# An attention kernel on one core: output products ahead of the P turns, the add of y ahead of the first pT_lo

## The chip, the cores and the metric

The kernel runs on one core of a Trainium2 chip (trn2), as one program in one launch. The metric is the device time of that launch in microseconds (us), as the median of several runs. The engines are TensorE (PE for its matmuls, PEld for its weight loads), VectorE (DVE), ScalarE (ACT), GpSimd (POOL) and SyncE (SP), which here issues nearly all DMAs.

## What is computed

x is 8 sequences of 128 tokens by 512. Two layers are added to it, each a conditioning step with a feed-forward network behind it:

```python
x = x + L0_ffn(L0_cond(x, weight, adapter_ids))        # adapter matmul, then base + gated LoRA
x = x + L1_ffn(L1_cond(x, Wq, Wk, Wv, Wo, ...))        # attention, then top-16-of-64 gated experts
```

The change lies in L1_cond, attention with a paged cache. With 32 query heads, 8 key/value heads of 128 elements, 512 cached keys and the 128 own ones:

```python
q, k, v = x @ Wq.T, x @ Wk.T, x @ Wv.T
q, k = rope(rmsnorm(q) * wq), rope(rmsnorm(k) * wk)
k_all, v_all = concat([k_cache[table], k]), concat([v_cache[table], v])   # 640 keys
P = softmax(q @ k_all.T / sqrt(128) + mask)
y = (P @ v_all) @ Wo.T
```

All is float32. The kernel gets this precision from operands split into a high and a low part in a faster format (names with _hi and _lo) and three products: hi x hi, hi x lo, lo x hi.

## The kernel before

Three stages follow each other: `layer0`, `attention`, `layer1_ffn`. Attention is a sequence of 64 units, unit u being one key/value head (u // 8) with its four query heads, for one sequence (u % 8). The projections and turns of unit 0 stand in front of it; unit 0 is "first", unit 63 "last", and a loop of two bodies (even and odd parity of the buffers) runs the 62 between. Each engine has its own list of instructions, written out by hand in its own `unit`, and semaphores tie the lists together. Nothing reorders them: an instruction that waits holds all that stand behind it on its engine.

PE's list (`unit`, L822) for unit u: the scores of heads 0 and 1 (L794, into `bank`), project_kv of unit u+1 (L758), scores of heads 2 and 3, project_q of u+1 (L766, 12 matmuls), a wait for the four exponentials (s_ex, L831), then the turns of P, `p_turn(u, k)` (L811), four 128x128 transposes for each of five key tiles k. `output(u-1)` (L805, 12 matmuls into b_y) multiplies the attention result of the unit before with Wo; it waits for s_ol, POOL's low part of oT. It stands between P turns 1 and 2. Behind P turn 3 comes a wait for the values (s_vs) and `pv(u, par, 0)` (L818, three matmuls that wait for s_ptl, DVE's pT_lo of that tile), P turn 4, `turn(u+1)` (L770: the cached keys into b_y, then krot_a at L779 behind a wait for DVE's krot_a, then rot_a at L782), and pv of tiles 1 to 4. The next unit's scores wait for qT_lo (s_qkl).

ACT's list: four exponentials (L889, each with a read of its sum), with oT_hi of the unit before (L884) behind the second; the squares of the next unit's k and q with their sums (`own`, L863 to L867); pT_hi of the five tiles (L880), each waiting for its P turn; the high parts of the turned keys and queries.

DVE's list (`unit`, L967): for each head the scores plus mask with their maximum (L973) and the bias (L979), and behind the first two heads out_norm(u-1) (L1010), which multiplies with `bc`, the reciprocal denominators that SP writes to memory and reads back broadcast (L698, L704). Then the reciprocal (L992), rotate_q(u+1) (L922 to L924), pT_lo 0 (L955), rotate_k and finish_k of u+1 (L932 to L944, the last of which adds krot_a and krot_b, both in SBUF), add_y(u-1) (L962, which adds b_y to yacc once output is done), pT_lo 1 to 4, and the low parts of the turned keys and queries (L948 to L951, the last is qT_lo).

POOL's list: oT_lo of the unit before (L1064), the norms of u+1 behind ACT's squares (L1046 to L1050), the add of rotate_q (L1054), one chunk of weights for the next group of heads split into w_hi (L1040) and w_lo (L1042, both inputs in SBUF; the profile names them wg_hi and wg_lo), and the cached values split in the same way (L1058, L1060).

SP's list for a unit: x of unit u+2, the page numbers, 8 of the 16 page loads (L66), the reciprocals out (L698), the mask, 4 loads, the broadcast in (L704), 4 loads, one chunk of weights (L694).

Of the kernel before, what the change touches and what calls it, by code (L numbers as in the profile page):

```python
# [593 lines left out]
def attention(nc, t, dram, keep):  # L594

    with ExitStack() as ctx:
# [6 lines left out]
        def sem(name):  # L603
            return ctx.enter_context(nc.semaphore(name))
# [58 lines left out]
        s_ex = sem("s_ex")  # L663
# [78 lines left out]
        def _(pe):  # L742
# [19 lines left out]
            def project_q(u, par):  # L762

                at = ((u // B) % 2) * WCOLS
                for m, (a, w, k) in enumerate(terms3):
                    mm = PE.matmul(b_q[:, :], xT[:, par, a, k], w[:, bass.ds(at + GQ * k, GQ)],  # L766
                                   start=(m == 0), stop=(m == len(terms3) - 1))
                mm.then_inc(s_qp, 1)
# [40 lines left out]
            def p_turn(u, k):  # L809
                for h in range(REP):  # L810
                    mm = PE.transpose(bank[(k % 4) // 2][:, 512 * (k % 2) + 128 * h:512 * (k % 2) + 128 * h + 128],  # L811
                                      P[:, h, 128 * k:128 * k + 128], ident[:, :])
                mm.then_inc(s_pt, 1)
# [8 lines left out]
            def unit(u, par, n):  # L822

                pe.wait_ge(s_qkl, 3 * u + 3)
                scores(u, (0, 1))
                if n != "last":
                    project_kv(u + 1, 1 - par)
                scores(u, (2, 3))
                if n != "last":
                    project_q(u + 1, 1 - par)  # L830
                pe.wait_ge(s_ex, 4 * u + 4)  # L831
                p_turn(u, 0)
                p_turn(u, 1)
                if n != "first":
                    output(u - 1)
                p_turn(u, 2)
                p_turn(u, 3)
                pe.wait_ge(s_vs, u + 1)
                pv(u, par, 0)
                p_turn(u, 4)  # L840
                if n != "last":
                    turn(u + 1, 1 - par)
                for k in range(1, KTILES):
                    pv(u, par, k)
# [64 lines left out]
        @block.vector  # L909
        def _(dve):  # L910
            V = nc.vector
            def tab(at, n, j, lo, hi, reps):
                a = rope[:, bass.ds(at, 1), n, j, lo:hi]
                return a.to_broadcast([128, reps, hi - lo]) if reps > 1 else a

            def rotate_q(u):

                at = u % B
                dve.wait_ge(s_sq, 5 * u + 5)
                q = b_q[:, :].rearrange("p (h d) -> p h d", h=REP)  # L920

                V.tensor_tensor(rot_a[:, :, :], q, tab(at, 0, 0, 0, HD, REP), ALU.mult).then_inc(s_rq, 1)  # L922
                V.tensor_tensor(rot_b[:, :, 0:64], q[:, :, 64:128], tab(at, 0, 1, 0, 64, REP), ALU.mult).then_inc(s_rq, 1)
                V.tensor_tensor(rot_b[:, :, 64:128], q[:, :, 0:64], tab(at, 0, 1, 64, 128, REP), ALU.mult).then_inc(s_rq, 1)  # L924

            def rotate_k(u, par):

                at = u % B
                dve.wait_ge(s_rs, 3 * u + 3)
                rk = rstd[:, par, REP:REP + 1]  # L930
                k1 = b_kv[:, 0:HD].unsqueeze(1)
                V.scalar_tensor_tensor(out=krot_a[:, :].unsqueeze(1), in0=k1, scalar=rk, in1=tab(at, 1, 0, 0, HD, 1),  # L932
                                       op0=ALU.mult, op1=ALU.mult).then_inc(s_rk, 1)
                V.scalar_tensor_tensor(out=krot_b[:, 0:64].unsqueeze(1), in0=k1[:, :, 64:128], scalar=rk, in1=tab(at, 1, 1, 0, 64, 1),
                                       op0=ALU.mult, op1=ALU.mult).then_inc(s_rk, 1)
                V.scalar_tensor_tensor(out=krot_b[:, 64:128].unsqueeze(1), in0=k1[:, :, 0:64], scalar=rk, in1=tab(at, 1, 1, 64, 128, 1),
                                       op0=ALU.mult, op1=ALU.mult).then_inc(s_rk, 1)

            def finish_k(u, par):

                dve.wait_ge(s_vh, u + 1)
                V.tensor_tensor(v_lo[:, par, LT], b_kv[:, HD:2 * HD], v_hi[:, par, LT].bitcast(F32), ALU.subtract).then_inc(s_kr, 1)
                dve.wait_ge(s_rk, 3 * u + 3)
                V.tensor_tensor(krot_a[:, :], krot_a[:, :], krot_b[:, :], ALU.add).then_inc(s_kr, 1)  # L944

            def turned(u, par):
                dve.wait_ge(s_kch, u + 1)
                V.tensor_tensor(kT_lo[:, 0:L], b_y[:, :], kT_hi[:, 0:L].bitcast(F32), ALU.subtract).then_inc(s_qkl, 1)  # L948
                dve.wait_ge(s_qkh, 2 * u + 2)
                V.tensor_tensor(kT_lo[:, L:NKEY], b_kv[:, 0:128], kT_hi[:, L:NKEY].bitcast(F32), ALU.subtract).then_inc(s_qkl, 1)  # L950
                V.tensor_tensor(qT_lo[:, :], b_q[:, :], qT_hi[:, :].bitcast(F32), ALU.subtract).then_inc(s_qkl, 1)  # L951

            def p_lo(u, k):
                dve.wait_ge(s_pth, 5 * u + k + 1)
                V.tensor_tensor(pT_lo[:, k % NPT], bank[(k % 4) // 2][:, 512 * (k % 2):512 * (k % 2) + 512],  # L955
                                pT_hi[:, k % NPT].bitcast(F32), ALU.subtract).then_inc(s_ptl, 1)

            def add_y(u):
                dve.wait_ge(s_y, u + 1)
                dve.wait_ge(s_ya, u + 1)  # L960
                ya = yacc[:, bass.ds(u % B, 1), :].rearrange("p o n -> p (o n)")
                V.tensor_tensor(ya, b_y[:, :], ya, ALU.add).then_inc(s_ya, 1)  # L962

            def halves(a):
                return a.rearrange("p (t n) -> p t n", t=2)

            def unit(u, par, n):  # L967
                dve.wait_ge(s_mk[par], (u // 2) * 16 + 16)

                def biggest(h):  # L970

                    wait_alone(dve, s_tick_dve, (s_sc, 4 * u + h + 1))
                    V.tensor_tensor_reduce(out=halves(P[:, h]), in0=bank[h % 2][:, :].rearrange("p (t n) -> p t n", t=2)[:, :, 0:NKEY // 2],  # L973
                                           in1=halves(mask[:, par]), scale=1.0, scalar=-3e38,
                                           op0=ALU.add, op1=ALU.max, accum_out=mx[:, h:h + 1]).then_inc(s_mx, 1)

                def bias(h):
                    dve.wait_ge(s_mx, 4 * u + h + 1)
                    V.tensor_scalar(nb[:, h:h + 1], mx[:, h:h + 1], -1.0, rstd[:, par, h:h + 1], ALU.mult, ALU.mult).then_inc(s_nb, 1)  # L979

                biggest(0)
                biggest(1)
                bias(0)
                bias(1)
                if n != "first":
                    out_norm(u - 1)
                biggest(2)
                bias(2)
                biggest(3)
                bias(3)  # L990
                dve.wait_ge(s_ex, 4 * u + 4)
                V.reciprocal(rden[:, par], den[:, :]).then_inc(s_rd, 1)  # L992
                if n != "last":
                    rotate_q(u + 1)
                p_lo(u, 0)
                if n != "last":
                    rotate_k(u + 1, 1 - par)
                    finish_k(u + 1, 1 - par)
                if n != "first":
                    add_y(u - 1)  # L1000
                for k in range(1, KTILES):
                    p_lo(u, k)
                if n != "last":
                    turned(u + 1, 1 - par)

            def out_norm(u):

                dve.wait_ge(s_pv, 5 * u + 5)
                dve.wait_ge(s_bc, 16 * u + 16)
                V.tensor_tensor(oT[:, :].rearrange("p (h s) -> p h s", h=REP), b_o[:, :].rearrange("p (h s) -> p h s", h=REP),  # L1010
                                bc[:, :, :].rearrange("p s h -> p h s"), ALU.mult).then_inc(s_ot, 1)

            rotate_q(0)
            rotate_k(0, 0)
            finish_k(0, 0)
            turned(0, 0)
            unit(0, 0, "first")
            with dve.Fori(0, (UNITS - 2) // 2) as i:
                unit(2 * i + 1, 1, "body")
                unit(2 * i + 2, 0, "body")  # L1020
            unit(LAST, 1, "last")
            out_norm(LAST)
            add_y(LAST)
# [416 lines left out]
```

## Time and profile before

| what | value |
|---|---|
| runs | 1340.99, 1345.89, 1347.51 us; median 1345.89 |
| profiled execution, span from its first to its last instruction | 1341.5 us |
| PE matmuls busy | 1262.0 us (94%) |
| DVE busy | 943.3 us (70%) |
| ACT busy | 685.7 us (51%) |
| POOL busy | 590.5 us (44%) |
| attention's 64 units | from 135 us to 1269 us of the span |

The profiled execution has no time of its own beside its span, which lies 4.4 us under the median of the runs and within them. A busy share says how long an engine had work, not whether somebody waited for it. PE is busy nearly throughout; what counts is the order in which one unit's instructions release each other, and how far apart the first scores of two units lie.

### The profile page before, as it was taken

Reading aid. Unit: us, or ns where it says so; the run is one execution under the profiler, and the core shown is the slowest. Engines: PE = TensorE matmul, PEld = TensorE weight load, DVE = VectorE, ACT = ScalarE, POOL = GpSimd, SP = SyncE. Lnnn points to the kernel's source line nnn. Section 1 sums busy time; section 2 is a strip of 40 time slices with the busy share of each in tenths; the row PEclk is TensorE's granted clock in tenths of the full one; section 3 lists DMA queues with packets and bytes.
Section 4 is the critical chain, followed back from the end, with each engine's and each line's share of the span. In section 5 each row is a group of like instructions: output and inputs, shape, how many; then the busy total and the mean of one; then the engine's idle time right before and its main releaser. Section 6 shows DMA issues by size and latency. Waiting matters only on the chain. (4 is left out here: it accounts for less than half of the span.)

```text
span 1341.5 us, 33028 instructions
## 1 busy us (share of the span) xinstructions
PE 1262.0 (94%) x7416; PEld 1100.6 (82%) x7416; DVE 943.3 (70%) x2317; ACT 685.7 (51%) x1904; POOL 590.5 (44%) x624
## 2 busy tenths in 40 slices
PE   4786999999999999999999999999999999999798
PEld 3665888888888888888888888888888888888586
DVE  7984677777777677767677777767767777677365
ACT  5331555555555555555555555555555555555221
POOL 3563344444444444444444444444444444444100
PEclk8998999999999999999999999999999999999899
DMA  7563343334333443343334333443334333443111
GB/s 254 202 203 133 87 107 106 105 105 108 107 94 97 96 106 102 104 105 105 107 108 99 92 102 100 99 107 105 105 106 108 105 93 99 94 108 76 35 60 40
DMA packets 112750, 143.28 MB, mean 107 GB/s; under 512 B 31317, under 2 KB 77270, under 8 KB 112727
## 3 DMA queue, kind: packets, MB, share of 16 engines
q1 hardware_dynamic: 110424, 136.74, 37.6%
q10 hardware_dynamic: 2304, 6.29, 1.2%
q8 instruction: 8, 0.13, 0.0%
q14 instruction: 14, 0.11, 0.0%
HBM read 134.41 MB, written 8.53 MB: 107 GB/s over the span
## 5 line engine op out<-in xcount | busy, mean ns | idle before, releaser
L889 ACT ACTIVATE P<-P,nb,rstd 128x640 f32<-128x640 f32 x256 | 235.2, 920 | 333.5 <-DVE nb L979 326.6
L973 DVE CUSTOM_DVE_ANT_0 P<-bank,mask 128x640 f32<-128x640 f32 x256 | 210.9, 824 | 122.7 <-PE bank L794 112.9
L1064 POOL TENSOR_TENSOR oT_lo<-oT,oT_hi 128x512 fp32r<-128x512 f32 x64 | 83.0, 1297 | 413.2 <-ACT oT_hi L884 413.2
L880 ACT ACTIVATE pT_hi<-bank 128x512 fp32r<-128x512 f32 x320 | 179.4, 612 | 160.8 <-PE bank L811 160.8
L955 DVE TENSOR_TENSOR pT_lo<-bank,pT_hi 128x512 fp32r<-128x512 f32 x320 | 201.7, 676 | 1.8 <-ACT pT_hi L880 1.8
L811 PEld LDWEIGHTS bank<-ident,P 128*128 128x128 f32 x1280 | 147.1, 141 | 59.3 <-ACT P L889 41.9
L811 PE MATMUL bank<-ident,P 128*128 128x128 f32 x1280 | 175.3, 276 | 19.2 <-ACT P L889 18.5
L766 PE MATMUL b_q<-wg_hi,xT 128*128 (+1 forms) x512 | 138.8, 393 | 0.0
L818 PE MATMUL b_o<-pT_hi,v_hi 128*128 128x512 f32 x320 | 137.1, 428 | 1.6 <-DVE pT_lo L955 1.6
L818 PE MATMUL b_o<-pT_lo,v_hi 128*128 128x512 f32 x320 | 126.4, 395 | 0.0
L818 PE MATMUL b_o<-pT_hi,v_lo 128*128 128x512 f32 x320 | 126.1, 394 | 0.0
L794 PE MATMUL bank<-kT_hi,qT_hi 128*128 128x320 f32 x512 | 117.6, 311 | 2.0 <-DVE qT_lo L951 1.8
L794 PE MATMUL bank<-kT_hi,qT_lo 128*128 128x320 f32 x512 | 117.2, 310 | 0.0
L794 PE MATMUL bank<-kT_lo,qT_hi 128*128 128x320 f32 x512 | 117.0, 310 | 0.0
L922 DVE TENSOR_TENSOR rot_a<-b_q,rope 128x512 f32<-128x512 f32 x64 | 44.3, 692 | 99.8 <-ACT junk L867 99.8
L766 PEld LDWEIGHTS b_q<-wg_hi,xT 128*128 128x128 f32 x512 | 94.0, 189 | 15.9
L1042 POOL TENSOR_TENSOR wg_lo<-wg_raw,wg_hi 128x640 f32 (+1 forms) x63 | 98.4, 1563 | 15.6 <-POOL wg_hi L1040 15.6
L794 PEld LDWEIGHTS bank<-kT_hi,qT_hi 128*128 128x128 f32 x512 | 87.2, 190 | 8.5 <-DVE qT_lo L951 2.4
L1010 DVE TENSOR_TENSOR oT<-b_o,bc 128x512 f32<-128x512 f32 x64 | 69.1, 1080 | 31.2 <-DMA bc<-rden_dram 29.3
L758 PE MATMUL b_kv<-wg_hi,xT 128*128 (+1 forms) x512 | 83.3, 286 | 3.5 <-PEq L79 3.5
L1046 POOL TENSOR_TENSOR rs_a<-ss,c_mul 128x5 f32<-128x5 f32 x64 | 12.6, 197 | 167.8 <-ACT junk L867 167.8
L794 PEld LDWEIGHTS bank<-kT_hi,qT_lo 128*128 128x128 f32 x512 | 86.1, 189 | 0.0
(206 smaller groups left out, 2698.0 us busy)
## 6 DMA issues: line engine op xcount, KB each, us to landing
xT<-x1T_dram SPq DMA_DIRECT2D x64, 512.0 KB, 4.2
raw<-in_kv SPq DMA_DIRECT2D x1024, 32.0 KB, 1.8
wg_raw<-in_wg SPq DMA_DIRECT2D x71, 320.0 KB, 3.0
bc<-rden_dram SPq DMA_DIRECT2D x64, 256.0 KB, 3.4
mask<-mask_dram SPq DMA_DIRECT2D x64, 160.0 KB, 3.2
raw<-in_loraT SPq DMA_DIRECT2D x4, 1024.0 KB, 5.7
w_raw<-in_loraT SPq DMA_DIRECT2D x4, 1024.0 KB, 5.8
x1T_dram<-base_raw ACTq DMA_DIRECT2D x8, 512.0 KB, 3.0
```

The costliest lines, as they stand in the source:

```text
L758: mm = PE.matmul(b_kv[:, 0:2 * HD], xT[:, par, a, k], w[:, bass.ds(at + WQ + 2 * HD * k, 2 * HD)], start=(m == 0), stop=(m == len(terms3) ...
L766: mm = PE.matmul(b_q[:, :], xT[:, par, a, k], w[:, bass.ds(at + GQ * k, GQ)], start=(m == 0), stop=(m == len(terms3) - 1))
L794: mm = PE.matmul(out[:, 512 * half:512 * half + NKEY // 2], a[:, q], k[:, NKEY // 2 * half:NKEY // 2 * (half + 1)], start=(m == 0), stop=( ...
L811: mm = PE.transpose(bank[(k % 4) // 2][:, 512 * (k % 2) + 128 * h:512 * (k % 2) + 128 * h + 128], P[:, h, 128 * k:128 * k + 128], ident[:, :])
L818: mm = PE.matmul(b_o[:, :], v[:, par, k], p[:, k % NPT], start=(k == 0 and m == 0), stop=(k == KTILES - 1 and m == 2))
L880: A.activation(pT_hi[:, k % NPT], bank[(k % 4) // 2][:, 512 * (k % 2):512 * (k % 2) + 512], ACT.Copy).then_inc(s_pth, 1)
L889: A.activation(P[:, h], P[:, h], ACT.Exp, bias=nb[:, h:h + 1], scale=rstd[:, par, h:h + 1], accum_out=den[:, h:h + 1]).then_inc(s_ex, 1)
L955: V.tensor_tensor(pT_lo[:, k % NPT], bank[(k % 4) // 2][:, 512 * (k % 2):512 * (k % 2) + 512], pT_hi[:, k % NPT].bitcast(F32), ALU.subtrac ...
L973: V.tensor_tensor_reduce(out=halves(P[:, h]), in0=bank[h % 2][:, :].rearrange("p (t n) -> p t n", t=2)[:, :, 0:NKEY // 2], in1=halves(mask ...
L1010: V.tensor_tensor(oT[:, :].rearrange("p (h s) -> p h s", h=REP), b_o[:, :].rearrange("p (h s) -> p h s", h=REP), bc[:, :, :].rearrange("p ...
L1042: G.tensor_tensor(w_lo[:, bass.ds(at, CH)], w_raw[:, par], w_hi[:, bass.ds(at, CH)].bitcast(F32), ALU.subtract).then_inc(s_ws, 1)
L1064: G.tensor_tensor(oT_lo[:, :], oT[:, :], oT_hi[:, :].bitcast(F32), ALU.subtract).then_inc(s_ol, 1)
```

## The change

On PE, `output(u - 1)` goes from between P turns 1 and 2 to in front of the wait for the exponentials, so that all four P turns stand together. On DVE, `add_y(u - 1)` goes from behind finish_k to in front of pT_lo 0. The number of instructions is the same on each engine, and ACT, POOL and SP have the lists of before.

```diff
--- before.py
+++ after.py
@@ -828,13 +828,11 @@
                 scores(u, (2, 3))
                 if n != "last":
                     project_q(u + 1, 1 - par)
-                pe.wait_ge(s_ex, 4 * u + 4)
-                p_turn(u, 0)
-                p_turn(u, 1)
                 if n != "first":
                     output(u - 1)
-                p_turn(u, 2)
-                p_turn(u, 3)
+                pe.wait_ge(s_ex, 4 * u + 4)
+                for k in range(4):
+                    p_turn(u, k)
                 pe.wait_ge(s_vs, u + 1)
                 pv(u, par, 0)
                 p_turn(u, 4)
@@ -992,12 +990,12 @@
                 V.reciprocal(rden[:, par], den[:, :]).then_inc(s_rd, 1)
                 if n != "last":
                     rotate_q(u + 1)
+                if n != "first":
+                    add_y(u - 1)
                 p_lo(u, 0)
                 if n != "last":
                     rotate_k(u + 1, 1 - par)
                     finish_k(u + 1, 1 - par)
-                if n != "first":
-                    add_y(u - 1)
                 for k in range(1, KTILES):
                     p_lo(u, k)
                 if n != "last":
```

## Rows read from the trace of the kernel before

**Rows 1.** Busy time by stretch, first scores of unit 1 to those of unit 63; busy us of each engine, granted clock

```profile
core 0: us, PE busy (x) PEld busy (x) DVE busy (x) ACT busy (x) POOL busy (x), PEclk, DMA share, GB/s
153.07:1242.13 1089.06, 1073.12 (x6449) 944.95 (x6449) 780.93 (x1922) 605.84 (x1736) 513.49 (x559) 1.00 0.39 101
```

**Rows 2.** Who waited for whom, whole span; us in total, times, longest

```profile
PEld bank L811 <- ACT P L889: 41.9, 64, 3.5
DVE oT L1010 <- DMA bc<-rden_dram: 29.3, 39, 1.8
```

**Rows 3.** Timeline of the SP queue, broadcasts of units 1 and 60; start, us

```profile
167.18 0.34 SPq L704 DMA_DIRECT2D bc<-rden_dram  x1
...
1207.47 0.35 SPq L704 DMA_DIRECT2D bc<-rden_dram  x1
```

**Rows 4.** Timeline of PE, unit 27, an undisturbed one, to the next scores

```profile
608.77 0.46 PE L794 MATMUL bank<-kT_hi,qT_hi 128*128 128x320 f32 x2
...
615.57 1.07 PE L766 MATMUL b_q<-wg_hi,xT 128*128 x4
...
616.51 1.09 PE L811 MATMUL bank<-ident,P 128*128 128x128 f32 x8
...
620.24 1.04 PE L811 MATMUL bank<-ident,P 128*128 128x128 f32 x8
...
621.03 0.48 PE L818 MATMUL b_o<-pT_hi,v_hi 128*128 128x512 f32 x1
...
622.69 0.27 PE L779 MATMUL b_kv<-ident,krot_a 128*128 128x128 f32 x1
...
626.03 0.45 PE L794 MATMUL bank<-kT_hi,qT_hi 128*128 128x320 f32 x2
```

**Rows 5.** Timeline of ACT, the same unit: last sum of an exponential, pT_hi 2

```profile
616.27 0.18 ACT L889 ACTIVATION_READ_ACCUMULATOR P<-P,nb,rstd 128x1 f32 x1
...
620.88 1.09 ACT L880 ACTIVATE pT_hi<-bank 128x512 fp32r<-128x512 f32 x2 [1.99 <-PE bank L811]
```

**Rows 6.** Timeline of DVE, the same unit: pT_lo 0, krot_a, add_y, pT_lo, qT_lo

```profile
619.39 0.68 DVE L955 TENSOR_TENSOR pT_lo<-bank,pT_hi 128x512 fp32r<-128x512 f32 x1
...
620.83 0.29 DVE L944 TENSOR_TENSOR krot_a<-krot_a,krot_b 128x128 f32<-128x128 f32 x1
621.04 0.68 DVE L962 TENSOR_TENSOR yacc<-b_y,yacc 128x512 f32 x1
621.65 2.47 DVE L955 TENSOR_TENSOR pT_lo<-bank,pT_hi 128x512 fp32r<-128x512 f32 x4
...
624.83 0.68 DVE L951 TENSOR_TENSOR qT_lo<-b_q,qT_hi 128x512 fp32r<-128x512 f32 x1
```

**Rows 7.** Timeline of POOL, the same unit: the low part of the weights

```profile
621.95 1.56 POOL L1042 TENSOR_TENSOR wg_lo<-wg_raw,wg_hi 128x640 f32 x1 [0.25 <-POOL wg_hi L1040]
```

**Rows 8.** Timelines: ACT and DVE in unit 63, DVE and PE in unit 0

```profile
1250.69 0.60 ACT L880 ACTIVATE pT_hi<-bank 128x512 fp32r<-128x512 f32 x1 [1.20 <-PE bank L811]
...
1251.32 0.69 DVE L955 TENSOR_TENSOR pT_lo<-bank,pT_hi 128x512 fp32r<-128x512 f32 x1 [1.62 <-ACT pT_hi L880]
...
147.25 0.68 DVE L955 TENSOR_TENSOR pT_lo<-bank,pT_hi 128x512 fp32r<-128x512 f32 x1
...
148.08 0.47 PE L818 MATMUL b_o<-pT_hi,v_hi 128*128 128x512 f32 x1 [1.56 <-DVE pT_lo L955]
```

**Rows 9.** Timelines of DVE and POOL ahead of attention: three pairs that overlap

```profile
12.48 2.51 DVE L360 TENSOR_TENSOR xT_lo<-xT_raw,xT_hi 128x512 fp32r<-128x512 f32 x1 [0.24 <-ACT xT_hi L462]
...
12.01 2.44 POOL L293 TENSOR_TENSOR w_lo<-raw,w_hi 128x1024 fp32r<-128x1024 f32 x1 [11.58 <-ACT w_hi L461]
...
16.92 0.69 DVE L332 SCALAR_TENSOR_TENSOR yacc<-yacc 128x512 f32<-128x512 f32 x1
...
16.99 2.86 POOL L293 TENSOR_TENSOR wg_lo<-w_raw,wg_hi 128x1024 fp32r<-128x1024 f32 x1 [2.55 <-ACT wg_hi L461]
...
38.53 2.61 DVE L342 TENSOR_SCALAR yacc<-keyno,seq_f 1x512 bf16<-1x512 f32 x1
...
38.52 2.35 POOL L293 TENSOR_TENSOR wg_lo<-w_raw,wg_hi 128x1024 fp32r<-128x1024 f32 x1 [3.73 <-ACT wg_hi L461]
```

## The prediction

> **What bounds the kernel now.** I read the busy shares by stage first, then the waits, then two queues, then one unit of the attention stage row by row. The 62 units from the first scores of unit 1 to those of unit 63 take 1089.06 us, 17.57 us each, with TensorE (PE) busy for 1073.12 us of them at a granted clock of 1.00, the upper level of 2.4 GHz [rows 1]. An undisturbed unit, from the first scores at 608.77 to the next at 626.03, takes 17.26 us without any idle PE [rows 4]. 62 of these would be 1070.1 us, so some 19 us are lost to waits. The waits name them: the first turn of P waits for the last exponential (41.9 us by the weight loads, which start early and so overstate it), and behind that VectorE (DVE) waits 29.3 us for the broadcast of the reciprocal denominators [rows 2]. Why that broadcast is late shows in the SP queue: its issues at 167.18 and 1207.47 are 59 units apart, 17.63 us each [rows 3]. SP's list of page loads is a loop of about that length, longer than PE's 17.26, so it falls behind until PE waits for it. PE is the bound of a unit, SP that of the average. The change moves no DMA.
>
> **The edit on PE.** It moves 12 matmuls. In the unit shown they stand between the P turns at 616.51 and those at 620.24; now they start at about 616.51, behind the last q projection. That group of four takes 616.51 - 615.57 = 0.94 us, so 12 cost 2.82 us and the first P turn starts at 619.33 [rows 4]. Two changes of kind of matmul go away; I cost this at nothing to 0.1 us gained. oT_lo is there in time in undisturbed units. Where the exponential is late, output now fills PE's wait: of the 19 us nearly all can go. That is the whole gain, bounded by 19 us, and SP's 17.63 us would give most of it back anyway.
>
> **What then waits.** Output used to cover what follows the first P turn on ScalarE (ACT) and DVE. Now the copy pT_hi of turn 0 starts 0.64 us after the turn (620.24 to 620.88) [rows 4, 5], at 619.97; the exponential ended at 616.27 + 0.18 = 616.45 and ACT's squares are long done. DVE's pT_lo follows 0.63 us after that copy's start (1250.69 to 1251.32) [rows 5, 8], at 620.60. Before, pT_lo 0 ran at 619.39 [rows 6], so it is 1.21 us later. The first product with V can start 0.83 us after pT_lo (147.25 to 148.08, a case in which PE waited) [rows 8], at 621.43 where it started at 621.03 [rows 4]: 0.40 us lost each unit, 0.37 if output starts as soon as the projection lets it.
>
> **add_y.** It is 0.61 us of DVE's queue either way (621.04 to 621.65) [rows 6]. In front of pT_lo 0 it starts when output ends, at about 619.5, and is through by 620.2, under the wait for pT_hi. It costs nothing while that wait stands; if the exponential is over 0.4 us late it pushes pT_lo 0 by what exceeds this. b_y is free earlier, so the next turn's wait for it is only looser.
>
> **What DVE's shift runs into.** This decides my forecast. Behind pT_lo 0 stand rotate_k and finish_k. The last of these, L944, adds krot_b to krot_a, both in SBUF, 1.44 us after pT_lo 0 starts (619.39 to 620.83) [rows 6]. So it comes at 620.60 + 1.44 = 622.04. GpSimd (POOL) is tied to the exponential and the squares, not to the P turns, and stays: its subtraction wg_lo, L1042, starts at 621.95 and runs 1.56 us, to 623.51 [rows 7]. The stage ahead of attention shows what two such instructions do to each other. L360, two SBUF inputs, took 2.51 us at 12.48 beside POOL's subtraction of 12.01 to 14.45, and ended 0.54 us after it [rows 9]; a subtraction as long from PSUM takes 0.68 us [rows 6]. So DVE stands still until POOL is through, with 0.14 us of it already done. Who comes first decides: a DVE instruction that started at 38.53 beside POOL's at 38.52 took 2.61 us, until after POOL's end; one that started at 16.92 kept its 0.69 us, and POOL's of 16.99 stretched from 2.44 to 2.86 [rows 9]. L944 at 622.04 is 0.09 us behind POOL; with output 0.03 us earlier it is 0.06 behind. It would have to come some 0.07 us before POOL to be sure of winning, and anything up to 1.4 us late loses. Bounds of this cost: nothing, and POOL's whole 1.56 us. I take 623.51 - 622.04 nearly whole, as the estimate sits just inside POOL's instruction.
>
> **The sum.** L944 takes 0.29 us [rows 6]; 0.15 of it remain after POOL, so it ends at 623.66. The next DVE instruction starts 0.08 us before that end (621.04 against 620.83 + 0.29) [rows 6], so pT_lo 1 at 623.58. From pT_lo 1 to the end of qT_lo DVE has 3.86 us without a wait (621.65 to 624.83 + 0.68) [rows 6]: 627.44. PE follows a release after 0.06 us (616.45 to 616.51) [rows 4, 5], so the next scores start at 627.50. PE's own way is shorter: the turn of krot_a at 623.72, and from there the 3.34 us from 622.69 to 626.03 [rows 4] give 627.06. The loss of 0.40 us at the first product lies inside this wait and is not added. A unit becomes 627.50 - 608.77 = 18.73 us. 62 units: 1161.3 us instead of 1089.06, so 72.2 us more, the late exponentials now hidden (their 19 us are in the 1089.06). Unit 63 has no L944 and its output comes a little earlier: nothing to 0.5 us. From the profiled execution's span of 1341.5 us this is 1413.7. That span is 4.4 us under the median of the runs, 1345.89; I add the 72.2 to the median: **1418 us**. SP, at 17.63 us, is then ahead and waits; its broadcasts land before DVE wants them, and the 29.3 us of [rows 2] vanish.
>
> **A rule weighed.** In the trace PE's clock stayed at 2.4 GHz through all 62 units although the P turns waited again and again [rows 1, 2]. "TensorE: Matmul & The Clock Gate" of the Trainium skill, section "A second HAM failure mode: psum-queue depth-cycling", says that frequent micro-idles between groups of matmuls can make the clock swing between its levels. The changed unit has three short stalls, some 1.5 us in 18.73. The sum above keeps the upper level throughout, as the row has it; what the other would give is rival 3.
>
> **Rivals.** (1) **L944 comes before POOL's wg_lo.** Then POOL waits 0.3 us, which nobody needs, and only the stall of 0.37 to 0.40 us in front of the first product is left. A unit is 17.63 to 17.66 us, just SP's pace; 62 are 1093 to 1095 us, so 4 to 6 us more: 1350 us. This is the end on the other side (not slower). It decides at one point: the order of two starts that I put 0.06 to 0.09 us apart from rows rounded to 0.01, with POOL's times rough. For it: the margin is that small, and the summed steps are five. Against it: each latency I left out makes DVE later, none earlier, and the first units, where SP is not yet late, have nothing that holds POOL back. (2) **Mixed.** The units of one parity, or those whose exponential is late (POOL moves with it, DVE does not up to 0.4 us), win, the others lose; but a lost unit lets SP catch up, so late exponentials die out. Half of each: 31 x (18.73 - 17.65) = 33 us under the forecast, 1384 us. (3) **The clock swings.** If a quarter of PE's 17.26 us in each unit ran at 1.2 GHz and took at most twice as long, that adds 4.3 us per unit, 267 us: 1685. The waits for P of before, at clock 1.00 [rows 1, 2], speak against it. (4) **Faster.** PE takes back the late exponentials, the stall turns out under 0.2 us and SP's pace gives way: at most 19 us, 1327. SP's 17.63 us from 167 to 1207 speaks against any of it.
>
> **How the numbers follow.** Forecast (all or nearly all units blocked, 1418; its own range 1409 to 1424, from 0.15 us less to 0.10 us more in a unit) 0.58; rival 1 0.24, in which 0.04 pass the bound of slower and 0.01 that of faster; rival 2 0.13; rival 3 0.03; rival 4 0.02. A measurement of this kernel tells about 0.5% (6.7 us) from no change. Faster: 0.01 + 0.02 and some noise, 0.04. Same: 0.19. Slower: 0.58 + 0.04 + 0.13 + 0.03 = 0.78, taken as 0.77. As rival 1 holds more than the 0.2 that may be left out, the range has to reach to it: 1346 to 1424.
>
> **What would show it.** In the changed profile: L944's median 1.5 to 1.8 us instead of 0.30, ending 0.15 us after L1042; first scores 18.7 us apart; no late broadcasts; SP waiting; the first product behind pT_lo 0; clock 1.00. L944 still at 0.3 us and L1042 above 1.57 would make it rival 1 and the forecast wrong.

## The result

The changed kernel takes 1415.7 us (median of 4 runs, 1414.94 to 1419.53) against 1346.7 us before in the same comparison: a ratio of 1.052, 95% interval 1.049 to 1.055. It is slower by 69 us. The forecast was 72 us, 1418 us in all.

The profiled execution has a span of 1417.7 us. From the first scores of unit 1, at 160.31, to those of unit 63, at 1322.24, it takes 1161.93 us where [rows 1] has 1089.06, so 18.74 us a unit instead of 17.57. These 72.9 us are the change's. The rest of the difference between the two spans is not: the stage ahead is 7.2 us longer (160.31 against 153.07) and what follows unit 63's first scores 3.9 us shorter (95.5 against 99.4 us). Both go with the granted clock in the main. The stage ahead had 0.90 before and 0.88 in the changed kernel; e1 below, with the changed order and 0.90, is at 154.4. Behind unit 63's first scores it was 0.91 and 0.96 (rows in the section on the prediction). Busy time by stretch, same columns as in [rows 1], the stage ahead in both kernels first:

```profile
core 0: us, PE busy (x) PEld busy (x) DVE busy (x) ACT busy (x) POOL busy (x), PEclk, DMA share, GB/s
0.00:153.07 153.07, 106.31 (x509) 86.46 (x510) 113.02 (x229) 56.37 (x113) 70.21 (x57) 0.90 0.55 185
...
0.00:160.31 160.31, 109.74 (x509) 89.42 (x510) 115.73 (x229) 56.17 (x113) 68.42 (x57) 0.88 0.52 177
...
160.31:1322.24 1161.93, 1116.31 (x6449) 949.79 (x6448) 872.93 (x1922) 610.24 (x1736) 511.59 (x559) 1.00 0.35 95
```

The counts of instructions are those of before (give or take a lost record). DVE's busy time went from 780.93 us in [rows 1] to 872.93 with the same 1922 instructions; the clock stayed at 1.00. So something on DVE takes longer. Grouped by tile it is nearly all one line, the add of krot_a and krot_b (L942 in the changed kernel, L944 before, with 0.29 us in [rows 6]); ns as minimum, median and maximum. Some 1.28 us more in each of 62 units are 80 of the 92 us; the rest is that fewer of DVE's instructions overlap:

```profile
L942 DVE TENSOR_TENSOR krot_a<-krot_a,krot_b x64: 476/1581/1598, 138.7 to 1316.8; 128x128 f32<-128x128 f32 x64
```

One unit of the changed kernel, PE first (start, us, what), to be laid beside [rows 4]:

```profile
647.53 0.56 PE L794 MATMUL bank<-kT_hi,qT_hi 128*128 128x320 f32 x2
...
649.39 0.64 PE L758 MATMUL b_kv<-wg_hi,xT 128*128 x4
...
655.34 1.10 PE L805 MATMUL b_y<-wg_hi,oT_hi 128*128 x4
...
658.13 1.91 PE L811 MATMUL bank<-ident,P 128*128 128x128 f32 x16
660.14 0.50 PE L818 MATMUL b_o<-pT_hi,v_hi 128*128 128x512 f32 x1
...
662.49 0.33 PE L779 MATMUL b_kv<-ident,krot_a 128*128 128x128 f32 x1 [0.52 <-DVE krot_a L942]
...
663.10 0.50 PE L818 MATMUL b_o<-pT_hi,v_hi 128*128 128x512 f32 x1
...
666.28 0.42 PE L794 MATMUL bank<-kT_hi,qT_hi 128*128 128x320 f32 x1
```

DVE in the same unit, to be laid beside [rows 6]:

```profile
658.49 0.69 DVE L960 TENSOR_TENSOR yacc<-b_y,yacc 128x512 f32 x1 [0.16 <-PE b_y L805]
659.40 0.69 DVE L953 TENSOR_TENSOR pT_lo<-bank,pT_hi 128x512 fp32r<-128x512 f32 x1 [0.21 <-ACT pT_hi L878]
...
660.84 1.60 DVE L942 TENSOR_TENSOR krot_a<-krot_a,krot_b 128x128 f32<-128x128 f32 x1
662.36 2.47 DVE L953 TENSOR_TENSOR pT_lo<-bank,pT_hi 128x512 fp32r<-128x512 f32 x4
...
665.55 0.67 DVE L949 TENSOR_TENSOR qT_lo<-b_q,qT_hi 128x512 fp32r<-128x512 f32 x1
```

POOL in the same unit, the answer to [rows 7]:

```profile
659.77 0.73 POOL L1038 CAST wg_hi<-wg_raw 128x640 f32 x1
660.75 1.55 POOL L1040 TENSOR_TENSOR wg_lo<-wg_raw,wg_hi 128x640 f32 x1 [0.25 <-POOL wg_hi L1038]
```

L942 starts 0.09 us behind POOL's L1040 (660.84 and 660.75; 0.09 to 0.12 us in all 62 units) and ends 0.14 us behind its end (662.44 and 662.30), and everything after it, pT_lo 1 to 4, qT_lo, the next scores, hangs on it: qT_lo ends at 666.22, the scores start at 666.28. Who waited for whom over the whole span (us in total, times, longest) says the same. PE now waits for krot_a and for qT_lo:

```profile
PEld b_kv L779 <- DVE krot_a L942: 50.3, 63, 4.3
PEld bank L794 <- DVE qT_lo L949: 37.3, 64, 2.1
PE b_kv L779 <- DVE krot_a L942: 35.4, 63, 4.1
...
PEld b_o L818 <- DVE pT_lo L953: 21.2, 62, 0.3
DVE pT_lo L953 <- ACT pT_hi L878: 13.9, 64, 0.4
```

No row is left for the late broadcast, and the wait for the exponentials of [rows 2] is down to 0.2 us. SP, which waited for nobody in the middle of attention before, now waits in nearly every unit for what POOL splits (waits of its queue):

```profile
SPq L52 <- POOL wg_lo L1040: 33.7, 56, 1.4
SPq L52 <- POOL v_lo L1058: 26.1, 58, 1.1
```

### The profile page after: what moved, and what is told of

It reads as the page before. It is cut to its first block and busy times, and to the rows that moved or that the text cites. A ratio compares the mean times of both kernels' runs of the same rounds, so it can differ in the third digit from the quotient of the medians.

```text
span 1417.7 us, 33028 instructions
## 1 busy us (share of the span) xinstructions
PE 1305.0 (92%) x7416; PEld 1105.3 (78%) x7416; DVE 1038.0 (73%) x2317; ACT 689.7 (49%) x1904; POOL 586.9 (41%) x624
## 5 line engine op out<-in xcount | busy, mean ns | idle before, releaser
L878 ACT ACTIVATE pT_hi<-bank 128x512 fp32r<-128x512 f32 x320 | 170.5, 602 | 175.7 <-PE bank L811 175.7
L811 PE MATMUL bank<-ident,P 128*128 128x128 f32 x1280 | 160.4, 272 | 0.0
L794 PE MATMUL bank<-kT_hi,qT_hi 128*128 128x320 f32 x512 | 124.1, 324 | 9.8 <-DVE qT_lo L949 1.8
L794 PEld LDWEIGHTS bank<-kT_hi,qT_hi 128*128 128x128 f32 x512 | 82.2, 190 | 37.7 <-DVE qT_lo L949 37.3
L1040 POOL TENSOR_TENSOR wg_lo<-wg_raw,wg_hi 128x640 f32 (+1 forms) x63 | 97.4, 1547 | 15.6 <-POOL wg_hi L1038 15.6
L942 DVE TENSOR_TENSOR krot_a<-krot_a,krot_b 128x128 f32<-128x128 f32 x64 | 99.1, 1548 | 0.0
L818 PEld LDWEIGHTS b_o<-pT_hi,v_hi 128*128 128x128 f32 x320 | 59.8, 187 | 38.0 <-DVE pT_lo L953 21.2
```

The lines of the kernel that those rows point to most:

```text
L794: mm = PE.matmul(out[:, 512 * half:512 * half + NKEY // 2], a[:, q], k[:, NKEY // 2 * half:NKEY // 2 * (half + 1)], start=(m == 0), stop=( ...
L818: mm = PE.matmul(b_o[:, :], v[:, par, k], p[:, k % NPT], start=(k == 0 and m == 0), stop=(k == KTILES - 1 and m == 2))
L878: A.activation(pT_hi[:, k % NPT], bank[(k % 4) // 2][:, 512 * (k % 2):512 * (k % 2) + 512], ACT.Copy).then_inc(s_pth, 1)
L1040: G.tensor_tensor(w_lo[:, bass.ds(at, CH)], w_raw[:, par], w_hi[:, bass.ds(at, CH)].bitcast(F32), ALU.subtract).then_inc(s_ws, 1)
```

## Experiments

The theory: the order of the change delays DVE's chain by some 1.2 us and so pushes the add of krot_a, with both inputs in SBUF, behind the start of POOL's wg_lo, which it then has to sit out. Rivals: the four P turns in a row with the stall behind them cost by themselves; add_y ahead of pT_lo costs. A second theory, of the time before: SP's list sets the average. Medians in the table are of the runs, ratios against the kernel before as measured beside each (1343.4 to 1346.7 us), units are the mean from the first scores of unit 1 to those of unit 63 in the profile. The times also hold the stage ahead of attention, which lasts 153 to 160 us until the first scores of unit 1 in these profiles, and the work behind unit 63's first scores, 95 to 100 us; both vary in the main with the granted clock. So the units decide where a few us matter. The diffs are cut to what matters, and `...` marks what is left out; those of e4 and e6 are against the kernel before, that of e9 against e7, the others against the changed kernel.

| kernel | median us | ratio, 95% interval | us per unit |
|---|---|---|---|
| before | 1346.7 | 1 | 17.57 |
| changed | 1415.7 | 1.049 to 1.055 | 18.74 |
| e1: changed, krot_b in PSUM | 1344.4 | 0.998 to 1.002 | 17.58 |
| e2: changed, values ahead of chunk on POOL | 1386.2 | 1.028 to 1.034 | 18.20 |
| e3: PE's edit alone | 1459.6 | 1.085 to 1.089 | 19.35 |
| e4: DVE's edit alone | 1423.1 | 1.057 to 1.063 | 18.76 |
| e5: changed, wg_lo in two halves | 1375.6 | 1.021 to 1.026 | 18.07 |
| e8: changed, wg_lo started later | 1346.8 | 0.999 to 1.003 | 17.57 |
| e6: before, x and mask loaded by ACT | 1321.1 | 0.981 to 0.985 | 17.25 |
| e7: e1 with e6 | 1338.2 | 0.995 to 0.999 | 17.53 |
| e9: e7 with its stall covered | 1338.2 | 0.993 to 0.997 | 17.44 |

**e1, the conflict taken away.**

```diff
-        krot_b = sb("krot_b", [128, HD])
...
+        krot_b = b_kv[:, 2 * HD:3 * HD]
```

> The changed kernel, with krot_b kept in the unused columns 256 to 383 of b_kv in PSUM, so that the add of krot_a and krot_b reads only one tensor from SBUF. Nothing else moves. Theory (DVE's add stands behind POOL's wg_lo because both read SBUF inputs): the add takes 0.28 to 0.30 us instead of 1.58, units go from 18.74 to about 17.63 us (only the 0.37 us stall in front of the first product with V is left), 1346 to 1352 us. Rival (the four P turns in a row and the stall in front of the first product are what costs): the add was slow because it waited for something else, units stay at 18.7 us, 1415 us.

Measured: 1344.4 us, no different from before, and 2 us under the lower end. In the unit shown the add runs at the same place, 0.10 us behind POOL's start, and takes 0.28 us beside it (timelines of POOL and DVE). POOL starts first in 35 of the 62 units, and the add takes 0.28 us in all:

```profile
624.74 1.56 POOL L1040 TENSOR_TENSOR wg_lo<-wg_raw,wg_hi 128x640 f32 x1 [0.25 <-POOL wg_hi L1038]
...
624.84 0.28 DVE L942 TENSOR_TENSOR krot_a<-krot_a,b_kv 128x128 f32<-128x128 f32 x1
```

One operand moved to PSUM and nothing else: the whole 71 us are this instruction's wait. The order of the P turns costs nothing on top here, as SP's list is the bound again; e7 shows what it costs by itself. The median unit is 17.53 us, the mean 17.58, as DVE waits for the broadcast again (22.9 us in 36 units).

**e2, another POOL instruction in the same place.**

```diff
-                    chunk(u + B, par, (u // B + 1) % 2, u if n == "body" else None)
                     values(u + 1, 1 - par)
+                    chunk(u + B, par, (u // B + 1) % 2, u if n == "body" else None)
```

> The changed kernel with POOL's values(u+1) ahead of its chunk of weights, so that v_hi (0.62 us) and v_lo (1.30 us) stand where wg_hi (0.79) and wg_lo (1.56) stood. Theory: DVE's add now runs into v_lo, which should run from 12.9 to 14.2 us after the first scores; the add ends 0.15 us after it, 0.55 to 0.60 us earlier than now, so units of about 18.15 us and 1377 to 1382 us. A dose of the same cost. Rival (the PE order or the add of y costs, not POOL): no change, 1415 us.

Measured: 18.20 us a unit where 18.15 was expected; 1386.2 us, 4 over the upper end. The add now ends 0.14 us behind v_lo (644.90 + 1.28 and 645.29 + 1.03):

```profile
644.90 1.28 POOL L1058 TENSOR_TENSOR v_lo<-raw,v_hi 128x512 fp32r<-128x512 f32 x1
...
645.29 1.03 DVE L942 TENSOR_TENSOR krot_a<-krot_a,krot_b 128x128 f32<-128x128 f32 x1
```

A shorter or earlier POOL instruction gives a shorter wait, as a dose should.

**e3, PE's edit alone**, add_y back behind finish_k.

```diff
-                if n != "first":
-                    add_y(u - 1)
                 p_lo(u, 0)
...
                     finish_k(u + 1, 1 - par)
+                if n != "first":
+                    add_y(u - 1)
```

> Only the edit on PE: output in front of the P turns, add_y where it was. Theory: pT_lo 0 is still paced by pT_hi, so the add of krot_a is still caught behind wg_lo to about 14.9 us after the first scores, and add_y now stands in DVE's chain behind it: 0.61 us more in each unit, 19.3 us, 1450 to 1456 us. Rival (add_y ahead of pT_lo is what delays DVE): close to the kernel before, 1346 to 1352 us.

Measured: 19.35 us a unit, 1459.6 us, 4 over the upper end. POOL and DVE in one unit:

```profile
675.16 1.54 POOL L1040 TENSOR_TENSOR wg_lo<-wg_raw,wg_hi 128x640 f32 x1 [0.25 <-POOL wg_hi L1038]
...
675.28 1.56 DVE L942 TENSOR_TENSOR krot_a<-krot_a,krot_b 128x128 f32<-128x128 f32 x1
676.76 0.68 DVE L960 TENSOR_TENSOR yacc<-b_y,yacc 128x512 f32 x1
```

So PE's edit brings the whole loss and 0.61 us more, as add_y stands in the chain behind the blocked add. The change's second part, add_y first, is worth 0.61 us a unit once the first part is made, and costs nothing there, as it runs under the wait for pT_hi.

**e4, DVE's edit alone**, output between P turns 1 and 2 as before.

```diff
+                if n != "first":
+                    add_y(u - 1)
                 p_lo(u, 0)
...
-                if n != "first":
-                    add_y(u - 1)
                 for k in range(1, KTILES):
```

> Only the edit on DVE: add_y ahead of pT_lo 0, output between P turns 1 and 2 as before. Theory: add_y waits for output's end at about 11.7 us after the first scores, pT_lo 0 starts at 12.3 and the add of krot_a at 13.7, again inside wg_lo (13.2 to 14.75): it ends at the same place, units of 18.7 us, 1410 to 1418 us. Rival (the order on PE costs, not where DVE's add falls): 1346 to 1352 us, or the 0.6 us by which pT_lo 0 is late against PE, about 17.9 us a unit and 1367 us.

Measured: 18.76 us a unit, and 1423.1 us, 5 over the upper end. The add starts later, 14.0 us after the first scores, and so waits less, 0.93 us, but ends where the changed kernel's does:

```profile
655.32 1.56 POOL L1042 TENSOR_TENSOR wg_lo<-wg_raw,wg_hi 128x640 f32 x1 [0.25 <-POOL wg_hi L1040]
...
656.09 0.93 DVE L944 TENSOR_TENSOR krot_a<-krot_a,krot_b 128x128 f32<-128x128 f32 x1
```

Two different delays of DVE, one by PE's order and one by its own, give the same unit, since POOL's end sets it. Either edit alone is as bad as both or worse.

**e5, half the wait.**

```diff
-                G.tensor_tensor(w_lo[:, bass.ds(at, CH)], w_raw[:, par], w_hi[:, bass.ds(at, CH)].bitcast(F32), ALU.subtract).then_inc(s_ws, 1)
+                G.tensor_tensor(w_lo[:, bass.ds(at, CH // 2)], w_raw[:, par, 0:CH // 2],
+                                w_hi[:, bass.ds(at, CH // 2)].bitcast(F32), ALU.subtract)
+                G.tensor_tensor(w_lo[:, bass.ds(at + CH // 2, CH // 2)], w_raw[:, par, CH // 2:CH],
+                                w_hi[:, bass.ds(at + CH // 2, CH // 2)].bitcast(F32), ALU.subtract).then_inc(s_ws, 1)
```

> The changed kernel with POOL's wg_lo split into two instructions of 320 columns each. Theory (DVE's add waits for the one POOL instruction that came first, and gets in behind it): the add now waits for the first half alone, some 0.8 us instead of 1.55, and ends at about 14.2 us after the first scores instead of 14.9; units of about 18.0 us, 1368 to 1375 us; POOL's second half is late by the add. Rival (the add waits until POOL's queue is idle): 1415 us or more.

Measured: 18.07 us a unit against 18.0, 1375.6 us at the median, just over the upper end. The add ends 0.14 us behind the first half's end (643.51 and 643.37), and POOL's second half takes 0.05 us more than the first:

```profile
642.50 0.87 POOL L1040 TENSOR_TENSOR wg_lo<-wg_raw,wg_hi 128x320 f32 x1 [0.25 <-POOL wg_hi L1038]
643.32 0.92 POOL L1042 TENSOR_TENSOR wg_lo<-wg_raw,wg_hi 128x320 f32 x1
...
642.60 0.91 DVE L942 TENSOR_TENSOR krot_a<-krot_a,krot_b 128x128 f32<-128x128 f32 x1
```

The waiting add does not wait for the second half, which follows the first without a gap: it gets in between the two.

**e8, the point that decides.** One more POOL instruction makes wg_lo start behind the add.

```diff
+        pad = sb("pad", [128, 256])
...
                 wait_alone(pool, s_tick_pool, (s_wh, n + 1))
+                G.memset(pad[:, :], 0.0)
                 G.tensor_tensor(w_lo[:, bass.ds(at, CH)], w_raw[:, par], w_hi[:, bass.ds(at, CH)].bitcast(F32), ALU.subtract).then_inc(s_ws, 1)
```

> The changed kernel with one more POOL instruction, a memset of 128x256 in a tile of its own that nobody reads, between POOL's wait and wg_lo, so that wg_lo starts some 0.3 us later, behind the start of DVE's add (0.11 us later than wg_lo now). It tests the point from which my rival 1 decides: who starts first. Theory: the add wins, takes 0.3 us, wg_lo stretches by at most 0.3 us, units of 17.5 to 17.65 us, 1343 to 1352 us, though POOL has more to do. Rival (POOL and DVE share, and the add pays for any overlap): the add stays above 1 us, units above 18.3 us, over 1390 us. If the memset is much shorter than 0.2 us the tie stays as it is and the time too.

Measured: 1346.8 us, no different from before, with more work than the changed kernel has. In the unit shown the add is 0.14 us ahead of wg_lo and takes its 0.28 us. Over the 62 units it is 0.06 to 0.65 us ahead, in 29 of them no more than 0.08, and takes at most 0.37 us. In those 29, wg_lo takes 1.62 to 1.64 us instead of 1.55 to 1.58. Late broadcasts are back (24.7 us in 35 units), and with them the distance of the two starts varies:

```profile
644.90 1.56 POOL L1042 TENSOR_TENSOR wg_lo<-wg_raw,wg_hi 128x640 f32 x1
...
644.76 0.28 DVE L943 TENSOR_TENSOR krot_a<-krot_a,krot_b 128x128 f32<-128x128 f32 x1
```

The memset, which only writes, does not hold the add: where the add starts 0.02 us behind it (732.43 and 732.41), it still takes 0.28 us. So 70 us hang on which of two starts comes first: 0.1 us behind costs the whole of POOL's instruction, 0.06 us ahead nothing. This is rival 1 of the prediction, made real.

**e6, SP relieved, on the kernel before.** The last lines are of ACT's unit; its loop runs one round less, and the two bodies of that round are written out behind it, so that the last one can leave out the load of x.

```diff
-                    wait_alone(sp, s_tick_sp, (s_qp, u + 1))
-                    load_x1T(sp, dram, keep, u + 2, par)
...
-                    load_mask(u + 2, par)
...
-            def unit(u, par, n):
+            def unit(u, par, n, more=True):
+                if n != "last" and more:
+                    load_x1T(act, dram, keep, u + 2, par)
+                if n == "body":
+                    act.dma_start(mask[:, 1 - par], dram["mask"][bass.ds((u + 1) % B, 1)].to_broadcast([128, NKEY])).then_inc(s_mk[1 - par], 16)
                 for h in range(REP):
...
```

> The kernel before, with the load of x for unit u+2 and the load of the mask (now for unit u+1) issued by ACT at the start of its unit, where it idles for some 5 us, instead of by SP. Theory (SP's list of 17.63 us a unit sets the average, PE's own unit is 17.26): SP needs about 16.4 us, the broadcasts are no longer late, all units take 17.26 us, 18 to 19 us less: 1324 to 1328 us. Rival (the broadcast is late for another reason, the DMA's own time or ACT's): 1340 us or more.

Measured: 1321.1 us, 22 less than before, measured beside it (1343.4), 3 to 4 more than expected and 3 under the lower end. No wait for the broadcast is left, and PE has no idle time in the whole stretch, first scores of unit 1 to those of unit 63:

```profile
154.30:1223.61 1069.31, 1069.31 (x6449) 944.66 (x6449) 781.60 (x1922) 603.11 (x1736) 512.46 (x559) 1.00 0.35 103
```

1069.31 us for 62 units is 17.25 each; [rows 1] had 1089.06. The 19.8 us between them were SP's list. This is the fastest kernel of the study.

**e7, both conflicts gone, in the order of the change**: the edits of e1 and e6 together.

> The changed kernel with krot_b in PSUM (as in e1) and the loads of x and mask issued by ACT (as in e6). Theory: with SP out of the way each unit takes PE's own 17.53 us of e1, in which the stall in front of the first product with V stays; e1's mean unit is 17.58, so only some 3 us less than e1: 1340 to 1343 us. The difference to e6, 0.27 us in each of 62 units or some 16 us, is then what the order of the change costs by itself, without POOL. Rival (output ahead of the P turns is as good as before once POOL and SP are out of the way): the same as e6, 1325 us.

Measured: 17.53 us a unit, 1338.2 us, 2 under the lower end (1336.45 to 1345.79 in 12 runs). One unit:

```profile
614.38:631.92 17.54, 17.44 (x106) 15.41 (x105) 12.81 (x31) 9.75 (x28) 8.20 (x9) 1.00 0.34 103
```

So the order of the change by itself, without POOL and SP, costs 17.53 - 17.25 = 0.28 us a unit, 17 us in all, against e6.

**e9, the stall covered.** The transposes of the cached keys, taken out of `turn` as `turn_cached`, go in front of the first product with V.

```diff
...
+                if n != "last":
+                    turn_cached(u + 1, 1 - par)
                 pe.wait_ge(s_vs, u + 1)
                 pv(u, par, 0)
...
```

> e7 with the four transposes of the cached keys (0.43 us) moved on PE from behind P turn 4 to between P turn 3 and the first product with V, where PE stalls. Theory (the stall of some 0.3 us in front of that product is all that the change's order still costs): PE's own unit falls to about 17.2 us, and then DVE's chain is the next bound: its pT_lo 1 starts at 13.4, qT_lo ends 3.85 us later at 17.27 and the next scores start 0.06 us behind it, 17.32 us a unit, 13 us less than e7: 1323 to 1328 us, not below e6 (17.25 us a unit, 1321 us). Rival (the stall is the start of the first product itself and not its wait for pT_lo): 17.5 us a unit as in e7, 1338 us.

Measured: 17.44 us a unit, 1338.2 us: a miss for both. The wait for pT_lo is gone from the waits, and the next one has come up, as expected, but 0.12 us later:

```profile
PEld bank L793 <- DVE qT_lo L957: 30.6, 64, 2.0
```

Now the scores wait, and a unit that starts out of such a wait is itself 0.10 us longer: the first 12 score matmuls take 1.86 us instead of 1.76, and all that follows is as much later. In the profiled executions the stretch from the first scores of unit 1 to those of unit 63 is 5.2 us shorter than in e7 (1081.4 against 1086.6). The medians do not show it; the two were not measured side by side, and the stages around the units vary by as much. What covers the stall on PE leaves DVE's chain as the bound.

## Why the prediction was right, and where it was off

- **What bounds a unit and what the average** was right: e6 frees SP and brings 17.57 to 17.25 us a unit.
- **Output's move** was costed well. The P turns start at 658.13 - 647.53 = 10.60 us after the first scores, forecast 619.33 - 608.77 = 10.56. The late exponentials are hidden, as said.
- **add_y** costs nothing in its new place, as said, and e3 shows what it costs elsewhere.
- **The stall in front of the first product** was mis-sized: 0.37 to 0.40 us forecast, 0.28 measured in e7. The hand-over from pT_lo to PE was taken from a case in unit 0 (0.83 us); here it took 0.74 (659.40 to 660.14). And the changes of kind of matmul, costed at nothing to 0.1 us, gained some 0.1. So rival 1's price of 1350 us was too high: e1 and e8, in which the add is not held, measure 1344.4 and 1346.8, no different from before. POOL paid less than the 0.3 us put down there, too: at most 0.1 us (e8).
- **L944 and POOL** decided, and were right: start 0.09 us behind wg_lo, forecast 0.09; end 0.14 behind its end, forecast 0.15. In the Trainium skill, "SBUF — State Buffer", section "Who interferes with whom", a DVE instruction with two inputs in SBUF contends with a GpSimd one that reads SBUF. By the section "SBUF: two separate sides" of the same page of the Trainium skill, the one that starts first has the shared ports for its whole instruction and the other is blocked. The trace agrees (1.58 us instead of 0.30): e1 shows that two inputs in SBUF are needed, e8 that the first start decides, e5 that the wait is for one instruction and no longer.
- **The sum** was 18.73 us a unit, measured 18.74. Part of this is two small errors that cancel: the stall's size does not enter, but the 0.10 us of a unit that starts out of a wait (its first 12 matmuls take 649.39 - 647.53 = 1.86 us) was left out, and the P turns and what hangs on them came some 0.06 us early.
- **The last unit** was forecast at nothing to 0.5 us; the profiled executions differ by 3.9 us there. The granted clock differs with it, 0.91 before and 0.96 in the changed kernel:

```profile
1242.13:1341.50 99.37, 82.55 (x460) 69.23 (x458) 49.36 (x166) 23.48 (x55) 6.84 (x9) 0.91 0.14 46
...
1322.24:1417.70 95.46, 78.93 (x459) 66.10 (x459) 49.33 (x166) 23.26 (x55) 6.84 (x9) 0.96 0.14 48
...
1223.61:1319.10 95.49, 78.63 (x460) 66.03 (x458) 49.34 (x166) 23.35 (x55) 6.83 (x9) 0.96 0.14 48
```

The third row is e6, which has PE's order of before: at the same clock of 0.96 it takes as long as the changed kernel. And e4, which has DVE's new order, takes 100.3 us there at 0.91. So the 3.9 us go with the clock and not with the change; no run here shows why one execution is granted more than another.
- **Rival 1** is what e8 makes real: with wg_lo 0.15 to 0.2 us later against the add the answer would have been no change. **Rival 2**, a mixture, did not occur: the add's median and its maximum are 1581 and 1598 ns. As the prediction says, the blocked units let SP catch up, no broadcast is late, and POOL's start lies 0.09 to 0.12 us ahead in each unit. In e8, where broadcasts are late, it varies by 0.6 us. **Rival 3** fell with the clock of 1.00.

## What to carry to other kernels

Before an instruction is moved, look where the other engine's instructions stand that can block those behind it: a chain that slides by 1.2 us can land on one that it used to miss. A DVE instruction with two SBUF inputs beside a POOL instruction that reads SBUF is such a place; one operand left in PSUM removes it. An engine that only issues DMAs can set the average of a kernel in which TensorE looks 94% busy: compare the spacing of its issues with the length of an undisturbed unit. And an edit whose two halves depend on each other (here add_y on output) has to be costed as a whole and by halves.

## What was not expected of the hardware

- The order of two starts decides within about 0.1 us: 0.09 to 0.12 us behind POOL loses 1.3 us (changed kernel), 0.06 us ahead loses nothing (e8). The kernel before was as close to a tie. There the same add starts 0.08 to 0.10 us ahead of POOL's wg_hi in all 62 units and wins each time; wg_hi then takes 0.78 us, against 0.72 in the changed kernel, where the add has moved away:

```profile
620.92 0.79 POOL L1040 CAST wg_hi<-wg_raw 128x640 f32 x1
...
620.83 0.29 DVE L944 TENSOR_TENSOR krot_a<-krot_a,krot_b 128x128 f32<-128x128 f32 x1
```

- A blocked instruction gets in between two back-to-back instructions of the other engine (e5: 642.60 + 0.91, just behind the end of the first half at 643.37).
- DVE's wait for POOL is in no list of waits: it shows only as a duration, 1581 ns at the median against 296.
- Scores that start out of a wait take 0.10 us more for their first 12 matmuls than scores behind running work (1.86 against 1.76 us), at the same granted clock of 1.00.
